# A mixture-of-experts kernel: input rows loaded in their natural order, and homes instead of a ring for the mixed tiles

## The chip, the cores and the metric

The kernel runs on one core of a Trainium2 chip. The metric is the device time of one execution in microseconds (us). The core has five engines that work at the same time and signal each other by semaphores: TensorE (PE, matrix products; its clock is granted at 2.4 or 1.2 GHz, printed as 1.00 or 0.50), VectorE (DVE), ScalarE (ACT), GpSimd (POOL) and SyncE (SP), which here only issues transfers. Transfers (DMAs) are carried by 16 DMA engines between device memory (DRAM) and the on-chip memory SBUF with its 128 partitions. PE writes its results to PSUM, a second on-chip memory of eight banks.

## The reference

```python
# x (64, 32, 512), cond_128 (64, 128)
h = gelu(embedding @ W0 + b0); h = gelu(h @ W1 + b1)
att = softmax(h @ W2 + b2)                                   # (64, 8)
agg_w = einsum('bk,koi->boi', att, weight[..., 0])           # one 32 x 32 matrix per batch item
agg_b = att @ bias_k
xm = einsum('boi,bih->boh', agg_w, x) + agg_b[:, :, None]    # "mixed" rows
xt = xm.reshape(-1, 512)                                     # 2048 tokens of 512
scores = softmax(xt @ router_w + router_b) + router_bias     # 16 experts in 4 groups
# keep the best 2 groups, then the best 2 experts of a token: gate (2048, 16)
for each expert: y += gate * ((silu(xt @ w1 + b1) * (xt @ w2 + b2)) @ w3 + b3)
z = (silu(xt @ sw1 + sb1) * (xt @ sw2 + sb2)) @ sw3 + sb3    # shared expert
return x + y + z
```

## The kernel before

The 2048 tokens are 16 tiles of 128 (`NT`), in four groups of four tiles (`NG`, `GT`). A tile is four batch items of 32 channels.

**Loading and mixing.** SP loads x group by group (L343 to L349). The four batch items of tile r of a group are put side by side in the same 32 partitions (block r), so that one group is four transfers of 256 KB, each to 32 partitions. The first two groups go to `x_early`, the other two to `late_region` (`x_late`). Behind them comes `shared_pack` (1536 KB, L353). PE mixes a group by 16 small products (L614) into four PSUM banks, one for each tile; ACT adds the bias and copies tile t to SBUF (L829), SP stores it to the DRAM tensor `xt_rows` (L358), PE transposes it (L628), and DVE copies the transposed tile to `xT` (L987). From `xT` come the router's logits (`chunk_logits`, `logits`) and the parts into which x and the shared weights are split for the shared expert's products (ACT L836, DVE L993, POOL L460).

**The ring.** The mixed tiles share four places in `xt_sb` (`RING`). Before ACT writes tile t, from tile 4 on, it waits until tile t-4 has been stored and transposed (L827, L828). ACT alternates from tile 2 on between the copy of a mixed tile and the copy of a part.

**Experts.** The weights of the 16 experts (768 KB each) go to 16 places in `wexp`. Places 8 to 11 are issued behind the four stores of a group (L362), 12 to 15 right after (L364). Then x of the first two groups is loaded a second time, in natural order (L366), because the output is added up in `x_early`; then the expert biases (`ebias`, L368), and places 0 to 7 (L376), which lie over the split parts and so wait for the shared expert's products (`up_done`).

**Routing and dispatch.** DVE works out the gates and the sorted places of all tokens (L1006 to L1139). POOL gathers rows of `xt_rows` by index (L487), tile by tile of 128 rows of one expert. Before its first step on an expert's tile PE waits for all expert weights: `half_loaded[0]` and `half_loaded[1]` (L769, L770). Then come some 34 such steps, each with products, a scatter to `expert_rows` and the next gather; at the end the expert rows are loaded back, scaled and added, and the output is stored.

SP issues its transfers in the order of the program and waits in that order too; all of them stand in one queue (q1 on the page), POOL's indirect ones in another (q0).

Of the kernel before, what the change touches and what calls it, by code (L numbers as in the profile page):

```python
# [19 lines left out]
def adaln_moe_ffn(nc, x, cond_pack, mix_pack, router_pack, shared_pack, expert_pack, expert_bias, down_bias, out):  # L20
# [38 lines left out]
    with ctx:  # L59
# [51 lines left out]
        xt_ring = xt_sb[:, :].rearrange("p (r d) -> p r d", d=DIM)  # L111
# [29 lines left out]
        mixes = psum[:, 4:8, :].rearrange("p g n -> p (g n)").rearrange("p (o j g r q) -> p r g q o j", o=BPT, g=NG, r=BPT, q=BPT)  # L141
        mixes_bias = psum[:, 3, 0:BS].rearrange("p (t r) -> p r t", r=BPT)
# [34 lines left out]
        mix_bias = sb("mix_bias", [P, NT])  # L177
        rev_e = sb("rev_e", [P, E])
# [47 lines left out]
        x_natural_loaded = sem("x_natural_loaded")  # L226
        xt_done = sem("xt_done")
        xt_ready = sem("xt_ready")
        xt_stored = [sem(f"xt_stored{r}") for r in range(RING)]
# [65 lines left out]

        def gs_of(g):
            return (gs_first, gs_second, gs_third, gs_last)[g]
# [42 lines left out]
        def _(sp):  # L340
            sp.dma_start(cond_in, cond_pack).then_inc(cond_loaded, 16)
            sp.dma_start(mix_w.rearrange("k j m -> k (j m)"), mix_pack).then_inc(mix_loaded, 16)
            for g in range(NG):  # L343
                dst = x_early[:, g * GT:(g + 1) * GT, :] if g < EARLY else \
                    x_late[:, (g - EARLY) * GT:(g - EARLY + 1) * GT, :]
                for r in range(BPT):
                    first = (g * BPT + r) * BPT
                    sp.dma_start(dst[r * IN_C:(r + 1) * IN_C], x[first:first + BPT].rearrange("q i d -> i q d")
                                 ).then_inc(x_loaded[g], 16)  # L349
                if g == 0:  # L350
                    sp.dma_start(router_sb[:, :], router_pack).then_inc(router_loaded, 16)
                    sp.dma_start(b3_sum, down_bias).then_inc(b3_loaded, 16)
# [3 lines left out]
            for t in range(NT):  # L356
                sp.wait_ge(xt_ready, t + 1)
                sp.dma_start(xt_dram[t * P:(t + 1) * P, :], xt_ring[:, t % RING, :]  # L358
                             ).then_inc(xt_stored[t % RING], 16)
                if t % GT == GT - 1:  # L360
                    place = HALF + t // GT
                    sp.dma_start(wexp[:, place, :], expert_pack[place]).then_inc(half_loaded[0], 16)  # L362
            for place in range(HALF + NG, E):
                sp.dma_start(wexp[:, place, :], expert_pack[place]).then_inc(half_loaded[0], 16)  # L364
            for g in range(EARLY):
                sp.dma_start(x_early[:, g * GT:(g + 1) * GT, :], group_of_x(g)).then_inc(x_natural_loaded, 16)  # L366
            sp.wait_ge(b3_ready, 1)
            sp.dma_start(ebias_flat, expert_bias.to_broadcast([P, E * 2 * INTER])).then_inc(half_loaded[0], 16)  # L368

# [28 lines left out]
        def _(pool):  # L398
# [58 lines left out]
            for u in (0, 1, W, 2, W + 1, 3, W + 2, W + 3, *range(GT, W)):  # L457
# [3 lines left out]
            pool.wait_ge(xtT_done, NT)  # L461
            for r in range(RING):
                pool.wait_ge(xt_stored[r], 16 * (NT // RING))
# [15 lines left out]
            pool.wait_ge(tables_ready, 1)  # L479

# [69 lines left out]
        def _(pe):  # L550
# [52 lines left out]
            for s in range(NT):  # L603
                if s % GT == 0:
                    g = s // GT
                    pe.wait_ge(x_loaded[g], 16 * BPT)
# [10 lines left out]
                if s % GT == 1 and s > GT:  # L617
                    chunk_logits(s // GT - 1)
                if s % GT == GT - 1 and s > GT:
# [7 lines left out]
                for c in range(C):  # L627
                    last = nc.tensor.transpose(psum[:, 5 + s % 2, c * P:(c + 1) * P],  # L628
                                               xt_ring[:, s % RING, c * P:(c + 1) * P], ident[:, :])
# [175 lines left out]
        def _(act):  # L805
# [11 lines left out]
            for r in range(BPT):  # L817
                rows = slice(r * IN_C, (r + 1) * IN_C)
                nc.scalar.activation(mix_bias[rows, :], mixes_bias[rows, r], ACT.Copy).then_inc(bias_copied, 1)
            for g in range(NG):  # L820
                copy_mixes(lambda dst, src: nc.scalar.activation(dst, src, ACT.Copy), g, BPT - 1
                           ).then_inc(mix_copied_too, 1)
            act.wait_ge(bias_copied, BPT)
            for t in range(NT):
                act.wait_ge(xt_done, t + 1)
                if t >= RING:
                    act.wait_ge(xt_stored[t % RING], 16 * (t // RING))  # L827
                    act.wait_ge(xtT_done, t - RING + 1)  # L828
                nc.scalar.activation(xt_ring[:, t % RING, :], psum[:, t % GT, :], ACT.Identity,  # L829
                                     bias=mix_bias[:, t:t + 1]).then_inc(xt_ready, 1)  # L830

                if 2 <= t < 2 + EARLY * GT:
                    u = t - 2
                    act.wait_ge(xT_ready, u + 1)
                    whole, part, _ = split_of(u)
                    nc.scalar.activation(part, whole, ACT.Copy).then_inc(part_ready, 1)  # L836
# [10 lines left out]
            act.wait_ge(xtT_done, NT)  # L847
            for r in range(RING):
                act.wait_ge(xt_stored[r], 16 * (NT // RING))
# [88 lines left out]
        def _(dve):  # L938
# [27 lines left out]
            for g in range(NG):  # L966
                for r in range(BPT - 1):
# [13 lines left out]
            for t in range(NT):  # L981
                if t % GT == 1 and t > GT:
                    copy_chunk_logits(t // GT - 1)
                dve.wait_ge(xtT_done, t + 1)
                if t == (NG - 1) * GT:
                    dve.wait_ge(mix_copied, NG)
                V.tensor_copy(xT[:, t // GT, :, (t % GT) * P:(t % GT + 1) * P],  # L987
                              psum[:, 5 + t % 2, :].rearrange("p (c n) -> p c n", c=C)).then_inc(xT_ready, 1)
                if t % 2 == 1 and 1 < t < GT * 2 + 2:
                    if t == 3:  # L990
                        dve.wait_ge(shared_loaded, 16)
                    whole, part, _ = split_of(EARLY * GT + t // 2 - 1)
# [133 lines left out]
            def shared_sum(g, tiles=range(GT)):  # L1126
                dve.wait_ge(*((x_natural_loaded, 16 * EARLY) if g < EARLY else
                              (x_again_loaded, 16 * (NT - EARLY * GT))))
# [157 lines left out]
```

## Time and profile before

| | us |
|---|---|
| median of 3 runs | 256.04 |
| lowest, highest | 254.58, 256.28 |
| the profiled execution, its own time | 257.06 |
| its span (first to last instruction) | 255.3 |

```profile
PE 231.4 (91%) x1179; PEld 151.0 (59%) x1180; DVE 130.2 (51%) x273; ACT 77.0 (30%) x173; POOL 107.5 (42%) x127
PE   7875078899999989999999999999999999999994
PEclk9957556999999999999999999999999999999999
DMA  6999994899997937965545544355454221999974
```

The first line gives busy time, share of the span and number of instructions of each engine. The others cut the span into 40 slices of 6.4 us: the busy share of PE in tenths, its granted clock in tenths of full speed, and the mean busy share of the 16 DMA engines.

### The profile page before, as it was taken

Reading aid. Unit: us, or ns where it says so; the run is one execution under the profiler, and the core shown is the slowest. Engines: PE = TensorE matmul, PEld = TensorE weight load, DVE = VectorE, ACT = ScalarE, POOL = GpSimd, SP = SyncE. Lnnn points to the kernel's source line nnn. Section 1 sums busy time; section 2 is a strip of 40 time slices with the busy share of each in tenths; the row PEclk is TensorE's granted clock in tenths of the full one; section 3 lists DMA queues with packets and bytes.
Section 4 is the critical chain, followed back from the end, with each engine's and each line's share of the span. In section 5 each row is a group of like instructions: output and inputs, shape, how many; then the busy total and the mean of one; then the engine's idle time right before and its main releaser. Section 6 shows DMA issues by size and latency. Waiting matters only on the chain.

```text
span 255.3 us, 4083 instructions
## 1 busy us (share of the span) xinstructions
PE 231.4 (91%) x1179; PEld 151.0 (59%) x1180; DVE 130.2 (51%) x273; ACT 77.0 (30%) x173; POOL 107.5 (42%) x127
## 2 busy tenths in 40 slices
PE   7875078899999989999999999999999999999994
PEld 7741044468875346667777777777776754444441
DVE  0372043558999978433343333333324321079995
ACT  3351063503147200333333333343433332100220
POOL 5088035640030245456666666666466331000080
PEclk9957556999999999999999999999999999999999
DMA  6999994899997937965545544355454221999974
GB/s 204 200 224 224 310 365 149 302 352 399 425 403 286 425 143 227 352 205 164 167 164 164 164 128 160 140 171 171 134 188 143 93 93 66 336 387 387 395 303 164
DMA packets 22091, 60.50 MB, mean 237 GB/s; under 512 B 2645, under 2 KB 2901, under 8 KB 21820
## 3 DMA queue, kind: packets, MB, share of 16 engines
q1 hardware_dynamic: 16476, 42.48, 48.5%
q0 software_dynamic: 5600, 17.83, 21.1%
q8 instruction: 8, 0.13, 0.2%
q14 instruction: 7, 0.06, 0.1%
HBM read 43.52 MB, written 17.30 MB: 238 GB/s over the span
## 4 chain that ended last, share of the span: by engine, by line
PE 71%; DVE 14%; issue 7%; DMA 5%; ACT 2%; DVEq 1%; POOL 0%; SPq 0%; POOLq 0%; ACTq 0%
PE psum L552 59%; PE psum L721 6%; PE psum L628 4%; DVE x_early L1211 4%; DMA wexp<-expert_rows 3%; DVE xT L1211 2%; PE psum L734 2%; ACT xt_sb L829 2%; DVE xT L947 1%; DVE xt_sb L1211 1%; DMA expert_rows<-late_region,to_slot 1%; DVE x_early L947 1%; DVE xT L987 1%; DVE r L1167 1%; DVE xt_sb L947 1%
## 5 line engine op out<-in xcount | busy, mean ns | idle before, releaser
L552 PE MATMUL psum<-wexp,r 128*128 x272 | 68.5, 381 | 0.4 <-DVE r L1167 0.2
L552 PEld LDWEIGHTS psum<-wexp,r 128*128 128x128 f32 x272 | 48.5, 190 | 22.9 <-issue 16.8
L947 DVE TENSOR_TENSOR r<-psum,ebias 128x256 f32<-128x256 f32 x34 | 14.4, 425 | 65.2 <-PE psum L552 64.1
L493 POOL DMA_INDIRECT expert_rows<-late_region,to_row x33 | 33.4, 1011 | 33.5 <-ACT late_region L890 24.7
L487 POOL DMA_INDIRECT late_region<-xt_rows,from_row x36 | 35.3, 980 | 17.9 <-issue 10.0
L552 PE MATMUL psum<-wexp,xt_sb 128*128 x68 | 34.8, 594 | 0.0
L552 PE MATMUL psum<-xT,shared_sb 128*128 128x512 f32 x64 | 28.0, 593 | 0.0
L884 ACT ACTIVATE r<-r 128x128 f32<-128x128 f32 x34 | 10.6, 311 | 56.2 <-DVE r L947 51.6
L628 PE MATMUL psum<-ident,xt_sb 128*128 128x128 f32 x64 | 13.3, 356 | 14.2 <-ACT xt_sb L829 14.1
L890 ACT ACTIVATE late_region<-psum 128x512 f32<-128x512 f32 x34 | 20.3, 598 | 15.3 <-issue 9.6
L1167 DVE COPY r<-psum 128x512 f32<-128x512 f32 x36 | 24.5, 681 | 0.2 <-PE psum L721 0.2
L628 PEld LDWEIGHTS psum<-ident,xt_sb 128*128 128x128 f32 x64 | 9.7, 186 | 24.4 <-ACT xt_sb L829 24.0
L552 PE MATMUL psum<-x_split,w_split 128*128 128x512 f32 x96 | 22.9, 394 | 0.0
L721 PE MATMUL psum<-ident,late_region 128*128 128x128 f32 x144 | 21.6, 273 | 0.9 <-DMA late_region<-xt_rows,from_row 0.9
L721 PEld LDWEIGHTS psum<-ident,late_region 128*128 128x128 f32 x144 | 17.9, 141 | 5.4 <-issue 1.9
L552 PEld LDWEIGHTS psum<-xT,shared_sb 128*128 128x128 f32 x64 | 12.0, 190 | 15.4 <-issue 14.6
L552 PEld LDWEIGHTS psum<-x_split,w_split 128*128 128x128 f32 x96 | 17.7, 188 | 4.4 <-issue 0.8
L987 DVE COPY xT<-psum 128x512 f32<-128x512 f32 x16 | 10.9, 689 | 11.3 <-PE psum L628 11.3
L829 ACT ACTIVATE xt_sb<-psum,mix_bias 128x512 f32<-128x512 f32 x16 | 10.3, 685 | 20.8 <-issue 12.4
L545 POOL TENSOR_TENSOR xt_sb<-xt_sb,wexp 128x512 f32<-128x512 f32 x2 | 3.0, 1528 | 28.3 <-ACT wexp L934 28.3
L880 ACT ACTIVATE xt_sb<-psum 128x128 f32<-128x128 f32 x34 | 9.4, 278 | 15.5 <-PE psum L734 8.9
L1211 DVE SCALAR_TENSOR_TENSOR x_early<-wexp,tops,x_early 128x512 f32<-128x512 f32 x16 | 10.9, 749 | 1.5 <-DMA wexp<-expert_rows 1.5
(177 smaller groups left out, 266.9 us busy)
## 6 DMA issues: line engine op xcount, KB each, us to landing
wexp<-expert_pack SPq DMA_DIRECT2D x16, 768.0 KB, 8.7
wexp<-expert_rows SPq DMA_DIRECT2D x8, 1024.0 KB, 13.8
xt_rows<-xt_sb SPq DMA_DIRECT2D x16, 256.0 KB, 2.6
x_early<-x SPq DMA_DIRECT2D x8, 256.0 KB, 8.5
late_region<-x SPq DMA_DIRECT2D x8, 256.0 KB, 14.4
x_early<-x SPq DMA_DIRECT2D x2, 1024.0 KB, 13.9
ebias<-expert_bias SPq DMA_DIRECT2D x1, 2048.0 KB, 19.1
out_dram<-x_early SPq DMA_DIRECT2D x8, 256.0 KB, 8.8
```

The costliest lines, as they stand in the source:

```text
L487: nc.gpsimd.indirect_dma_start(out=xg[:, i % RING, :], out_offset=None, in_=xt_dram[:, :], in_offset=bass.IndirectOffsetOnAxis(ap=from_row ...
L493: nc.gpsimd.indirect_dma_start(out=y_dram[:, :], out_offset=bass.IndirectOffsetOnAxis(ap=rows_of.bitcast(U32), axis=0), in_=y_sb[:, slot, ...
L552: return nc.tensor.matmul(dst, lhsT, rhs, start=start, stop=stop)
L628: last = nc.tensor.transpose(psum[:, 5 + s % 2, c * P:(c + 1) * P], xt_ring[:, s % RING, c * P:(c + 1) * P], ident[:, :])
L721: last = nc.tensor.transpose(psum[:, b, c * P:(c + 1) * P], xg[:, slot, c * P:(c + 1) * P], ident[:, :])
L829: nc.scalar.activation(xt_ring[:, t % RING, :], psum[:, t % GT, :], ACT.Identity, bias=mix_bias[:, t:t + 1]).then_inc(xt_ready, 1)
L884: nc.scalar.activation(s_sb[:, b, :], h_sb[:, b, 0, :], ACT.Silu).then_inc(s_ready, 1)
L890: nc.scalar.activation(y_sb[:, slot, :], psum[:, 6 + b, :], ACT.Copy).then_inc(y_ready, 1)
L947: return nc.vector.tensor_tensor(dst, a, b, op)
L987: V.tensor_copy(xT[:, t // GT, :, (t % GT) * P:(t % GT + 1) * P], psum[:, 5 + t % 2, :].rearrange("p (c n) -> p c n", c=C)).then_inc(xT_re ...
L1167: V.tensor_copy(xgT[:, b], psum[:, b, :].rearrange("p (c n) -> p c n", c=C)).then_inc(xgT_ready, 1)
L1211: ins = V.scalar_tensor_tensor(out=acc_tile(t), in0=rows_k[:, g, k, t % GT, :], scalar=tops[:, k, t:t + 1], in1=acc_tile(t), op0=ALU.mult, ...
```

## The change

x is loaded in natural order: a group is one transfer of 1 MB, row p of a tile in partition p. The mixing products are the same instructions on the same operands' shapes, but block r of tile q of a group now meets block q of tile r: the mixed tile r holds item r of each of the four natural tiles. The copies to `xT` and the stores to `xt_rows` put the rows back in order: DVE's copy writes four blocks of 32 columns, and a store writes four blocks of 32 rows that lie 128 rows apart in DRAM.

The ring is gone. Tiles 0 to 3 stay in `xt_sb`; tiles 4 to 15 lie in places 12 to 15 of `wexp`, three to a place. The weights of such a place are loaded when its three tiles are stored and transposed. x isn't loaded a second time. Two smaller moves: of the copies of the mixing matrices DVE does 8 and ACT 8 (before 12 and 4), and ACT copies four mixed tiles in a row and then four parts. `chunk_logits` and `logits` stand one step earlier in PE's program.

```diff
-                for r in range(BPT):
-                    first = (g * BPT + r) * BPT
-                    sp.dma_start(dst[r * IN_C:(r + 1) * IN_C], x[first:first + BPT].rearrange("q i d -> i q d")
-                                 ).then_inc(x_loaded[g], 16)
+                sp.dma_start(dst, group_of_x(g)).then_inc(x_loaded[g], 16)
...
             for t in range(NT):
                 sp.wait_ge(xt_ready, t + 1)
-                sp.dma_start(xt_dram[t * P:(t + 1) * P, :], xt_ring[:, t % RING, :]
-                             ).then_inc(xt_stored[t % RING], 16)
+                g, r = divmod(t, GT)
+                sp.dma_start(xt_dram[g * GN:(g + 1) * GN, :].rearrange("(q r o) d -> r q o d", q=BPT, r=BPT)[r],
+                             xt_tile(t)).then_inc(xt_stored[home_of(t)], 16)
...
-            for place in range(HALF + NG, E):
+            def load_over_xt(h):
+                first, end = XT_HOMES[h]
+                place = XT_PLACE + h - 1
+                sp.wait_ge(xt_stored[h], 16 * (end - first))
+                sp.wait_ge(xtT_done, end)
                 sp.dma_start(wexp[:, place, :], expert_pack[place]).then_inc(half_loaded[0], 16)
-            for g in range(EARLY):
-                sp.dma_start(x_early[:, g * GT:(g + 1) * GT, :], group_of_x(g)).then_inc(x_natural_loaded, 16)
+
+            for h in (1, 2, 3):
+                load_over_xt(h)
             sp.wait_ge(b3_ready, 1)
             sp.dma_start(ebias_flat, expert_bias.to_broadcast([P, E * 2 * INTER])).then_inc(half_loaded[0], 16)
+
+            load_over_xt(4)
...
             pool.wait_ge(tables_ready, 1)
+            for h, (first, end) in enumerate(XT_HOMES):
+                pool.wait_ge(xt_stored[h], 16 * (end - first))
...
-            for t in range(NT):
-                act.wait_ge(xt_done, t + 1)
-                if t >= RING:
-                    act.wait_ge(xt_stored[t % RING], 16 * (t // RING))
-                    act.wait_ge(xtT_done, t - RING + 1)
-                nc.scalar.activation(xt_ring[:, t % RING, :], psum[:, t % GT, :], ACT.Identity,
-                                     bias=mix_bias[:, t:t + 1]).then_inc(xt_ready, 1)
+            for g in range(NG):
+                for t in range(g * GT, (g + 1) * GT):
+                    act.wait_ge(xt_done, t + 1)
+                    nc.scalar.activation(xt_tile(t), psum[:, t % GT, :], ACT.Identity,
+                                         bias=mix_bias[:, t:t + 1]).then_inc(xt_ready, 1)
+                if 1 <= g <= EARLY:
+                    act.wait_ge(xT_ready, g * GT)
+                    for u in range((g - 1) * GT, g * GT):
+                        whole, part, _ = split_of(u)
+                        nc.scalar.activation(part, whole, ACT.Copy).then_inc(part_ready, 1)
...
-                V.tensor_copy(xT[:, t // GT, :, (t % GT) * P:(t % GT + 1) * P],
-                              psum[:, 5 + t % 2, :].rearrange("p (c n) -> p c n", c=C)).then_inc(xT_ready, 1)
+                V.tensor_copy(xT[:, t // GT, :, :].rearrange("p c (q r o) -> p r c q o", q=BPT, r=BPT)[:, t % GT],
+                              psum[:, 5 + t % 2, :].rearrange("p (c q o) -> p c q o", c=C, q=BPT)
+                              ).then_inc(xT_ready, 1)
```

On SP, at the start of the program, before (the shape is that of the written side, slowest dimension first; `x4` is four such transfers):

```order
L342 DMA xT<-mix_pack 128x1152
L348 DMA x_early<-x 32x4x512 x4
L351 DMA router_sb<-router_pack 128x164
L352 DMA ebias<-down_bias 102x512
L348 DMA x_early<-x 32x4x512 x4
L348 DMA late_region<-x 32x4x512 x8
L353 DMA shared_sb<-shared_pack 128x3072
L358 DMA xt_rows<-xt_sb 128x512 x4
L362 DMA wexp<-expert_pack 128x1536
```

And the same place on SP of the change:

```order
L350 DMA xT<-mix_pack 128x1152
L354 DMA x_early<-x 128x4x512
L356 DMA router_sb<-router_pack 128x164
L357 DMA ebias<-down_bias 102x512
L354 DMA x_early<-x 128x4x512
L354 DMA late_region<-x 128x4x512 x2
L358 DMA shared_sb<-shared_pack 128x3072
L364 DMA xt_rows<-xt_sb 4x32x512 x4
L368 DMA wexp<-expert_pack 128x1536
```

Sixteen transfers of x have become four, and a store of a mixed tile is written as 4x32x512 where it was 128x512.

Further on in SP's program, from the last group's stores to the first places of the experts, before:

```order
L358 DMA xt_rows<-xt_sb 128x512 [waits xt_ready] x4
L362 DMA wexp<-expert_pack 128x1536
L364 DMA wexp<-expert_pack 128x1536 x4
L366 DMA x_early<-x 128x4x512 x2
L368 DMA ebias<-expert_bias 128x4096 [waits b3_ready]
L376 DMA wexp<-expert_pack 128x1536 [waits up_done]
L376 DMA wexp<-expert_pack 128x1536
L376 DMA wexp<-expert_pack 128x1536 [waits up_done]
L376 DMA wexp<-expert_pack 128x1536 x5
```

And of the change:

```order
L364 DMA xt_rows<-wexp 4x32x512 [waits xt_ready] x4
L368 DMA wexp<-expert_pack 128x1536
L374 DMA wexp<-expert_pack 128x1536 [waits xtT_done,xt_stored1]
L374 DMA wexp<-expert_pack 128x1536 [waits xtT_done,xt_stored2]
L374 DMA wexp<-expert_pack 128x1536 [waits xtT_done,xt_stored3]
L379 DMA ebias<-expert_bias 128x4096 [waits b3_ready]
L374 DMA wexp<-expert_pack 128x1536 [waits xtT_done,xt_stored4]
L389 DMA wexp<-expert_pack 128x1536 [waits up_done]
L389 DMA wexp<-expert_pack 128x1536
L389 DMA wexp<-expert_pack 128x1536 [waits up_done]
L389 DMA wexp<-expert_pack 128x1536 x5
```

Four expert loads now wait for stores, the second load of x is gone, and all eight places 0 to 7 stand behind the load that waits for the last store.

## Rows read from the trace of the kernel before

**Rows 1.** Chain that ended last, in order: start us, us, what.

```profile
20.74 2.00 PE psum L552 x32
22.74 9.74 issue
32.48 0.70 ACT xt_sb L829
...
40.56 2.10 PE psum L552 x32
...
47.56 1.24 PE psum L552 x32
...
53.61 0.70 DVE xT L987
```

**Rows 2.** Transfers and waits of the ring: first store, shared weights, ACT.

```profile
L358 SPq DMA_DIRECT2D xt_rows<-xt_sb x1: 348/348/348, 15.9 to 15.9; - x1
...
DMA to landing us min/median/max: 16.5/16.5/16.5
...
L353 SPq DMA_DIRECT2D shared_sb<-shared_pack x1: 1247/1247/1247, 10.5 to 10.5; - x1
...
DMA to landing us min/median/max: 21.2/21.2/21.2
...
ACT xt_sb L829 <- issue: 12.4, 1, 12.4
```

**Rows 3.** Stretches: PE, PEld, DVE, ACT, POOL busy; granted clock; DMA share; GB/s.

```profile
2.00:28.00 26.00, 17.59 (x195) 12.65 (x194) 8.72 (x23) 7.75 (x21) 13.12 (x28) 0.76 1.06 225
...
28.00:32.00 4.00, 0.00 (x0) 0.00 (x0) 0.21 (x1) 0.00 (x0) 0.00 (x0) 0.50 0.96 393
...
80.00:90.00 10.00, 9.27 (x30) 3.98 (x29) 9.82 (x11) 4.37 (x11) 2.06 (x1) 1.00 1.00 414
...
218.00:236.00 18.00, 18.00 (x43) 7.96 (x42) 11.45 (x17) 1.38 (x2) 0.00 (x0) 1.00 1.04 386
```

**Rows 4.** The same view, stretches chosen by PE's granted clock.

```profile
26.00:42.00 16.00, 8.78 (x64) 5.21 (x64) 4.46 (x8) 4.61 (x8) 5.34 (x5) 0.50 0.87 315
43.00:54.00 11.00, 9.64 (x99) 6.12 (x99) 6.58 (x11) 5.57 (x10) 6.23 (x6) 1.00 0.79 273
```

**Rows 5.** Chain before the first expert step, in order.

```profile
98.63 0.61 DVE r L1167
99.24 0.14 issue
99.38 1.99 PE psum L552 x8
```

**Rows 6.** Transfers of the page: queue, number, KB each, median us to landing.

```profile
wexp<-expert_pack SPq DMA_DIRECT2D x16, 768.0 KB, 8.7
...
xt_rows<-xt_sb SPq DMA_DIRECT2D x16, 256.0 KB, 2.6
...
ebias<-expert_bias SPq DMA_DIRECT2D x1, 2048.0 KB, 19.1
```

**Rows 7.** Last two expert loads, issues of SP, POOL's first gather.

```profile
L376 SPq DMA_DIRECT2D wexp<-expert_pack x2: 448/466/485, 80.2 to 80.7; - x2
...
DMA to landing us min/median/max: 9.8/10.5/11.2
...
66.97 14.24 SPq L376 DMA_DIRECT2D wexp<-expert_pack  x8
...
92.51 1.20 POOL L487 DMA_INDIRECT late_region<-xt_rows,from_row  x1 [2.86 <-DVE from_row L1139]
```

**Rows 8.** One store with nothing else in the queue; the first transfer of all.

```profile
L358 SPq DMA_DIRECT2D xt_rows<-xt_sb x1: 319/319/319, 43.4 to 43.4; - x1
...
DMA to landing us min/median/max: 2.0/2.0/2.0
...
L341 SPq DMA_DIRECT2D xT<-cond_pack x1: 383/383/383, 0.8 to 0.8; - x1
...
DMA to landing us min/median/max: 2.4/2.4/2.4
```

**Rows 9.** Instructions in order of time around the first mixing products.

```profile
11.68 1.54 DVE L311 COPY r<-psum 32x128 f32<-32x128 f32 x4 [2.79 <-PE psum L552]
11.68 0.78 ACT L819 ACTIVATE mix_bias<-psum 32x16 f32<-32x16 f32 x4 [3.98 <-PE psum L552]
12.37 1.07 ACT L821 ACTIVATE r<-psum 32x128 f32<-32x128 f32 x4
...
12.92 1.13 PE L552 MATMUL psum<-x_early,r 32*32 32x512 f32 x11 [1.28 <-DVE r L311]
```

## What the change does to the time, forecast from the trace

> **What bounds the kernel now.** I read the chain that ended last first. From 54 us on it is PE nearly without a break up to the closing adds, and the change leaves that part's instructions alone. The one hole is early: PE ends the mixing products of the second group at 22.74, and nothing on the chain works until ACT copies tile 4 at 32.48 [rows 1]. ACT itself had waited 12.4 us there [rows 2]. The view names no releaser, so I looked for what lands then. Tile 4 takes tile 0's place in the ring, so ACT needs tile 0's store. That was issued at 15.9 and landed 16.5 us later, at 32.4 [rows 2]. It stood in SP's queue behind the shared weights, which were issued at 10.5 and landed at 31.7 [rows 2]. So the hole is the ring's wait for a store behind 6 MB of loads.
>
> Why the loads take so long is in the stretches. While x is loaded in blocks of 32 partitions the DMA engines are full (share 1.06) but move only 225 GB/s; as soon as only the shared weights are left, 393 [rows 3]. Loads of 2 KB rows to 128 partitions, late in the kernel, run at 386, and expert loads at 414 [rows 3].
>
> The hole has a second cost. PE stands at the 1.2 GHz level from 26 to 42 us and at 2.4 GHz from 43 on [rows 4]. A group of four tiles took 40.56 to 47.56 = 7.0 us, the last one 47.56 to 53.6 = 6.0, but the cold one 2.0 us of mixing plus 32.48 to 40.56, 10.1 us [rows 1].
>
> The next point where PE meets the DMAs is the first expert step. It started at 99.38, behind DVE's copy [rows 5], and needs all 16 expert loads. The last of these was issued at 80.7 and landed 11.2 us later, at 91.9 [rows 7]: 7 us to spare. This is where I look for the answer.
>
> **The compute side, part by part.** The first mixing product waited for the copies of the mixing matrices [rows 9]. DVE now does two of 0.39 us for the first group instead of three, but ACT does its four bias copies (0.78) and then two of 0.27 instead of one [rows 9]: ready at about 13.0 instead of 12.9. Both still finish before the first transposes, so this is worth 0 to 0.4 us. The second group's products start at about 20.5 as before. From there the hole of 9.7 us is gone, whatever else happens, since neither a store nor the queue stands before ACT. If PE stays at 1.2 GHz, three groups take 10.1 us each and the stage ends at 20.5 + 30.3 = 50.8 instead of 53.6: 2.8 us gained. If it is warm they take 6.0 each and it ends at 38.6: 15 us gained. ACT's four copies in a row and DVE's blocked copies keep their element counts, and POOL's splits are wanted only after the stage; I cost these at nothing, with 0.4 us as their bound if the blocked write runs slower on DVE. The chain from there to the expert step is moved bodily, so PE would be ready for it between 84 and 97 us.
>
> **The DMA side.** Loads of x go from 225 to 386 GB/s, and the second load of x (2.1 MB, 5.4 us at 386) goes. Against this stands the store. It was 128 rows; now its outermost dimension is four blocks of 32 rows. The trace has no such transfer, so I bound it. The nearest row for a change of shape alone is the load of x, where the same 256 KB in 32-partition form cost 1.16 us instead of 0.68 with full engines [rows 3]; nothing in the new instruction offers a finer cut than its outermost 4.
>
> The Trainium skill, page DMA: Bandwidth & Descriptors, section Why a DMA increments its semaphore by 16 and not by 1, says that a DMA uses the largest number of engines up to 16 that divides the outermost counts of both its sides, the lowest-numbered ones on this queue. For 4 and 128 that is four engines, the same four for every store; by the count of partitions alone it would have stayed 16. No row here shows it.
>
> Now those four engines' work until the last expert load, since every full-width load ends when its slowest engine does. First loads without x (1.06 MB) 2.7 us; x, 4.19 MB at 386, 10.9; shared weights, 1.57 MB at 414, 3.8; 16 stores at 2.72, 43.5; 16 expert loads of 0.786 MB at 414, 1.9 each, 30.4; ebias, 2.1 MB, 5.1 (sizes: [rows 6]); and the six gathers that POOL can issue before the first step, 0.68 each, 4.1, which share the engines. Together 100.5 us. The first transfer is issued at 0.8 and lands 2.4 us later, and a lone store lands in 2.0 of which 0.68 is data [rows 8]; so data starts near 1.5 and a landing adds 1.3. That makes 103.3. The same reckoning gives 29.9 for the shared weights before, where 31.7 was seen, so it is rather low; I add 0.7: **104.0**. (With the stores over all 16 engines the sum is 67.9, and the loads are done when up_done allows, long before they are needed.)
>
> The four engines are never idle in it: their queue holds loads until 19, then four times 10.9 us of stores and 1.9 of an expert, to 70. Tile 15's store lands at 69.5 and frees the load of place 15, behind which places 0 to 7 wait on SP; the engines have place 12 to 14 and ebias queued until then. POOL's gathers wait for all stores: before, the first went out at 92.5 [rows 7], now at 77.5 at the earliest, so these waits are just covered. If that cover went, a store later than 77.5 would hold back POOL, but not the expert loads.
>
> So PE is ready by 97 at the latest and waits for weights until 104.0. A first register read adds 0.5: start at 104.5 instead of 99.38, 5.1 us later. By then PE has idled for 7 to 20 us. Before, it worked from 33.2 to 42 or 43 at the low level after such a pause [rows 1, 4]; half of these 9.4 us would be lost, 4.7, if it took as long, and nothing if the steps hide it. I take 2.5. The change then costs 7.6 us of the path. After the first step the instructions, the queue's contents and the end are those of before. Against the profiled span of 255.3 us that is 262.9. The profiled run's own time (257.06) is 1.0 above the median, so I count from the median: 256.04 + 7.6 = **263.6 us**.
>
> **The rivals.** *The stores stay spread over 16 engines* (the other side): then only the compute side counts. Its place is the first mixing stage, its price 15 us if PE gets warm, 2.8 if not. PE stayed warm through the last group, which had no hole before it, so I take 14: 242 us. It decides as follows: with n engines to a store the sum is 57.0 + 43.5 x 4/n + 3.5; up to n = 4 it ends after 99.4, from n = 5 (95.3) on it ends before. For it speaks that the lone store now is wide; against it the outermost 4. *The queue just fits:* four engines, but a store needs at most 2.4 us, since four may each go faster than a sixteenth of 386. Then the loads end at 98.9, the gain and the loss cancel, and with 0 to 2.5 us of cold clock the time is 256 to 258.5. *The change does not do what it says:* the hole at 22.74 was something other than the ring and stays. Against it speaks that 32.4 and 32.48 coincide; the time would still be that of the DMA sum, so it shifts nothing while stores are narrow, and gives 256 where they are wide.
>
> **How the numbers follow.** Stores on four engines and over 1% slower: 0.68; the fit: 0.17; wide stores, 242 us or down to 253: 0.12; the hole stays with wide stores: 0.03. A measurement of this kernel can tell about 1% from no change, 253.5 to 258.6 us. Hence faster 0.12, same 0.20, slower 0.68. Within the likeliest case: without the added 0.7 and without cold clock +4.4; with all the 1.8 missed in the shared weights and the full cold loss +10.9; 260.4 to 267. The range takes in the fit too: 255 to 268; it leaves out the wide stores.
>
> **What will show it.** The second group's products end near 22.5 and ACT copies tile 4 at once; the shared weights land near 21; a lone store lands in about 4 us instead of 2.0; the last places land near 104; a hole opens in PE of 7 to 20 us before the first expert step, the largest of the kernel, released by the expert loads; the clock row shows 0.5 in it. The prediction is wrong if a store lands in 2 us, if PE starts the expert steps before 99, or if a store on four engines is much shorter than 2.7 us.

## The result and the profile after

| | us |
|---|---|
| before, median of 4 runs (lowest, highest) | 255.31 (254.47, 256.28) |
| after, median of 4 runs (lowest, highest) | 263.88 (263.12, 264.37) |
| ratio after/before, 95% interval | 1.033 [1.028, 1.039] |
| the profiled execution of after: its own time, its span | 263.12, 261.4 |

The changed kernel is 3.3% slower, 8.6 us; 263.6 us was forecast. Ratios, and the median of the kernel with the ring put back, leave out executions in the chip's slower state (over 1.5% above the fastest of the same kernel).

The page of after, the same four lines as shown of before, and what the DMA engines moved in each slice (a slice is 6.5 us here):

```profile
PE 229.8 (88%) x1179; PEld 150.9 (58%) x1180; DVE 130.7 (50%) x269; ACT 78.9 (30%) x177; POOL 107.3 (41%) x127
PE   7879999999982500999999999999999999999994
PEclk9957999999999755799999999999999999999999
DMA  7995453526999996144455535444445322899974
GB/s 200 333 405 213 163 171 125 191 106 240 433 423 406 413 403 243 58 135 150 159 179 167 162 129 157 156 160 161 161 161 169 112 85 82 306 386 387 395 294 161
```

PE's hole in the fifth slice is gone and a new one stands in slices 13 to 16. The DMA row has changed more: from the fourth slice to the tenth the engines are 20 to 60% busy, where they were nearly full in most of them before; from slice 11 to 15 they are full.

The chain of after (start us, us, what), at the places of [rows 1] and [rows 5]:

```profile
20.55 2.10 PE psum L566 x32
...
22.68 2.42 ACT wexp L842 x4
...
25.76 1.29 POOL x_split L473
...
33.85 2.51 POOL w_split L473 x2
...
40.34 0.44 DVE late_region L958
...
73.65 1.53 PE psum L566 x32
...
76.41 7.46 DMA late_region<-xt_rows,from_row
...
88.86 0.69 DVE r L1179
89.55 15.27 issue
104.82 3.46 PE psum L566 x8
...
109.80 0.30 PE psum L748
```

ACT copies tile 4 at 22.68, where it stood still until 32.48 before. The start of the router's work (L958) comes 17.0 us earlier than in before, where DVE's timeline has it here:

```profile
57.33 0.42 DVE L947 TENSOR_TENSOR late_region<-psum,router_sb 128x256 f32<-128x256 f32 x1 [1.16 <-PE psum L552]
```

Of these 17.0 us, 16.1 are still there at PE's next piece of 32 products (73.65, in before 89.75). The first gather then takes 7.46 us, amid expert loads (the DMA share is 1.02 from 80 to 90 us; later gathers land in 3.3 us), and PE is ready at 89.55, 9.8 us earlier than in before. There it stops for 15.27 us and starts the first expert step at 104.82 instead of 99.38 [rows 5]: 5.4 us later.

What it waits for is seen on SP. SP's issues in order of time (start us, us, transfer, count):

```profile
21.63 2.42 SPq L368 DMA_DIRECT2D wexp<-expert_pack  x1
24.09 9.85 SPq L364 DMA_DIRECT2D xt_rows<-wexp  x4
...
36.44 9.83 SPq L364 DMA_DIRECT2D xt_rows<-wexp  x4
...
47.33 11.31 SPq L364 DMA_DIRECT2D xt_rows<-wexp  x4
...
61.22 1.78 SPq L374 DMA_DIRECT2D wexp<-expert_pack  x3
63.05 1.09 SPq L379 DMA_DIRECT2D ebias<-expert_bias  x1
69.52 0.33 SPq L374 DMA_DIRECT2D wexp<-expert_pack  x1
69.90 11.12 SPq L389 DMA_DIRECT2D wexp<-expert_pack  x8
```

Four stores hold SP for 9.85 us, 2.46 each, although issuing one takes 0.32 us in a queue that has room [rows 8]. The stretches of after (columns as in [rows 3]) show what the engines do meanwhile, and in the hole:

```profile
28.00:33.00 5.00, 4.92 (x70) 2.95 (x64) 4.76 (x8) 4.54 (x9) 5.00 (x5) 1.00 0.26 104
...
52.00:57.00 5.00, 5.00 (x24) 3.98 (x23) 4.79 (x13) 1.03 (x2) 0.49 (x1) 1.00 0.28 107
...
92.00:98.00 6.00, 0.00 (x0) 0.00 (x0) 0.00 (x0) 0.00 (x0) 0.00 (x0) 0.50 1.02 402
```

0.26 of 16 engines is 4.2 engines, and they move 104 GB/s. That is four engines at 26 GB/s each, what a sixteenth of 402 to 414 GB/s is. The store runs on four engines, and while it does SP gets nothing else out. The expert loads, which would fill the other twelve, wait their turn in SP's program: the last eight are issued from 69.9 on, where the same kernel with wide stores (the first experiment) issues them from 50.64 on. The rule of the Trainium skill that the prediction quotes (DMA: Bandwidth & Descriptors) gives four engines for counts 4 and 128; the trace agrees, 0.26.

That they are the same four each time shows at the end of the hole, when the last store has been done for over 30 us (place 15's load, which waited for it, was issued at 69.52) and only loads to 128 partitions are left:

```profile
101.50:107.00 5.50, 2.18 (x5) 1.83 (x6) 0.00 (x0) 0.00 (x0) 0.00 (x0) 0.50 0.26 99
```

Twelve engines are done at about 101.5. Four are behind and work on until 107, through the first step. In the kernel with wide stores the engines fall idle together (share 1.04 from 73 to 74 us, 0.00 from 75 on). By the DMA view the last expert load of the changed kernel lands at 102.9 (issued at 77.6, 25.3 us to landing).

### The profile page after: what moved, and what is told of

Same layout as the page of the kernel before. It is cut to its first block, busy times and chain, and to the rows that moved or that the text cites. A ratio compares the mean times of both kernels' runs of the same rounds, so it can differ in the third digit from the quotient of the medians.

```text
span 261.4 us, 4058 instructions
## 1 busy us (share of the span) xinstructions
PE 229.8 (88%) x1179; PEld 150.9 (58%) x1180; DVE 130.7 (50%) x269; ACT 78.9 (30%) x177; POOL 107.3 (41%) x127
## 4 chain that ended last, share of the span: by engine, by line
PE 62%; DVE 17%; issue 9%; POOL 4%; ACT 3%; DMA 3%; DVEq 0%; POOLq 0%
PE psum L566 53%; PE psum L735 6%; DVE late_region L958 6%; DMA late_region<-xt_rows,from_row 3%; DVE xT L1223 3%; POOL w_split L473 2%; POOL x_split L473 2%; PE psum L748 1%; PE psum L642 1%; ACT r L836 1%; DVE r L958 1%; DVE xT L958 1%; ACT wexp L842 1%; DVE xt_sb L1223 1%; DVE xt_sb L958 0%
## 5 line engine op out<-in xcount | busy, mean ns | idle before, releaser
L566 PE MATMUL psum<-wexp,r 128*128 x272 | 69.8, 387 | 16.4 <-issue 16.3
L566 PEld LDWEIGHTS psum<-wexp,r 128*128 128x128 f32 x272 | 49.6, 194 | 39.3 <-issue 32.8
L958 DVE TENSOR_TENSOR r<-psum,ebias 128x256 f32<-128x256 f32 x34 | 14.4, 425 | 82.4 <-PE psum L566 82.4
L559 POOL TENSOR_TENSOR xt_sb<-xt_sb,wexp 128x512 f32<-128x512 f32 x2 | 3.2, 1597 | 27.9 <-ACT wexp L945 27.9
L473 POOL TENSOR_TENSOR x_split<-xT,x_split 128x512 fp32r<-128x512 f32 x8 | 10.7, 1358 | 5.8 <-ACT x_split L848 5.8
L566 PEld LDWEIGHTS psum<-wexp,xt_sb 128*128 128x128 f32 x68 | 10.3, 191 | 0.5 <-issue 0.4
L958 DVE TENSOR_TENSOR r<-r 128x128 f32<-128x128 f32 x34 | 9.6, 284 | 0.0
## 6 DMA issues: line engine op xcount, KB each, us to landing
wexp<-expert_pack SPq DMA_DIRECT2D x16, 768.0 KB, 13.4
```

The costliest lines, as they stand in the source:

```text
L473: T.tensor_tensor(rest, whole, part, ALU.subtract).then_inc(split_ready, 1)
L566: return nc.tensor.matmul(dst, lhsT, rhs, start=start, stop=stop)
L958: return nc.vector.tensor_tensor(dst, a, b, op)
```

## The experiments

All medians below are compared with runs of before on the same chip in the same series: 254.99 us for the first four kernels, 255.43 for the next four, 254.84 for the last three.

### Are the stores the loss?

The changed kernel with stores of 128 whole rows. Tiles then lie in the order of the mixing, so DVE swaps two pairs of bits of the gathered row numbers (four more short instructions):

```diff
-                sp.dma_start(xt_dram[g * GN:(g + 1) * GN, :].rearrange("(q r o) d -> r q o d", q=BPT, r=BPT)[r],
-                             xt_tile(t)).then_inc(xt_stored[home_of(t)], 16)
+                sp.dma_start(xt_dram[t * P:(t + 1) * P, :], xt_tile(t)).then_inc(xt_stored[home_of(t)], 16)
```

> The change with one part undone: a mixed tile is stored as it lies, 128 rows in one piece (128x512 instead of 4x32x512), and DVE swaps two bit fields of the gather's row numbers instead (four more instructions of 0.2 us). Natural loads and homes stay. Theory (the narrow store is what costs): the loads are no longer late, the routing chain already stands 16 us earlier in the changed kernel, so the first expert step starts near 84 us and the time is about 240 us. Rival (SP's waits for the homes, place 15 and places 0 to 7 behind the last store, delay the expert loads whatever the store's shape): first step at 100 or later, 258 us or more.

Measured: 240.96 us (240.44 to 241.49), 0.945 [0.941, 0.948]. SP's timeline, then the first step in the chain:

```profile
28.99 2.61 SPq L364 DMA_DIRECT2D xt_rows<-wexp  x4
```

```profile
84.62 1.99 PE psum L565 x8
```

Four stores hold SP for 2.6 us instead of 9.85, and the first step starts 20.2 us earlier than in the changed kernel. The form of the store, with the swap that belongs to it, separates 5.5% faster from 3.3% slower: 22.9 us between the two medians.

The same idea without the swap: per group four stores, one for each block of 32 partitions, each of 4 x 32 rows with the outermost count 32 (the waits for stored tiles then go by groups):

```diff
-            for t in range(NT):
-                sp.wait_ge(xt_ready, t + 1)
+            for g in range(NG):
+                sp.wait_ge(xt_ready, (g + 1) * GT)
...
+                for q in range(BPT):
+                    sp.dma_start(xt_dram[g * GN + q * P:g * GN + (q + 1) * P, :].rearrange("(r o) d -> o r d", r=BPT),
+                                 tiles[q * IN_C:(q + 1) * IN_C]).then_inc(xt_stored[g], 16)
```

> The change with stores cut the other way: four stores a group, each one block of 32 partitions over the four tiles, written as 32x4x512; the gather's row numbers are untouched. Theory (what counts is the outermost number of the store, here 32; a 32-partition transfer moves 225 GB/s, 1.16 us each, 18.6 us in all instead of 43.5): the loads are done near 79 us, before PE wants them, first step at 83 to 84 us, about 240 us. Rival (any store that reorders rows is slow, or the homes' waits are the cause): 258 us or more.

Measured: 240.22 us (239.97 to 240.55), 0.942 [0.9385, 0.945]; the chain has the first step at 83.53. This is the fastest kernel of the study, 15 us below before, with the row order in DRAM unchanged.

### How much does one store cost?

Four more stores into a spare tensor, behind the second group's, that nobody reads (the index work waits for them so that they are inside the measured part). Once in the changed kernel's form, once as 128 whole rows:

```diff
+                    if g == 1:
+                        for u in range(GT):
+                            sp.dma_start(spare_dram[0:GN, :].rearrange("(q r o) d -> r q o d", q=BPT, r=BPT)[u], x_early[:, u, :]).then_inc(spare_stored, 16)
```

> The change with four more stores of 256 KB in the form 4x32x512 to a DRAM tensor that nobody reads, issued on SP behind place 9's load. Theory (four engines carry them and are full until the last expert load): four times 2.5 us, first step 10 us later, about 274 us. Rival (the loads are late because SP waits, the engines have room): less than 3 us more.

> The same with the four more stores in the form 128x512, same bytes. Theory: four times 0.65 us on every engine, first step 2.6 us later, about 266.5 us. Rival (bytes count, not the form): the same as the four narrow ones.

Measured: four narrow ones 274.90 us (2 runs, 274.85 and 274.94), four wide ones 269.97 us (269.43, 270.51). The first steps stand at 115.77 and 110.69, 10.95 and 5.9 us later than the changed kernel's. The narrow ones hold SP for 9.51 us:

```profile
37.45 9.51 SPq L373 DMA_DIRECT2D spare_rows<-x_early  x4
```

10.95 us for four are 2.74 each, but 1.0 of it was there before the first extra store: SP's first expert load stood at 22.65, in the changed kernel at 21.63. In the profiles of the five kernels that are alike up to there it lies between 21.6 and 23.3. Without this 1.0 a narrow store costs 2.5 us on the path, what it holds SP for; 2.72 was forecast.

The four wide ones are a miss: 5.9 instead of the expected 2.6. SP's timeline shows that issuing them takes 2.81 us, and that the four narrow stores behind them take 12.57 instead of 9.83 us:

```profile
36.81 2.81 SPq L373 DMA_DIRECT2D spare_rows<-x_early  x4
39.67 12.57 SPq L366 DMA_DIRECT2D xt_rows<-wexp  x4
```

SP is done with the group at 52.24 instead of 46.27, 6.0 us late, and as late at place 15's load (75.46 instead of 69.52). The wide stores' own data should take four engines 2.7 us (4 x 0.68). The stretches show where a part of the rest lies. In order, the kernel with four more narrow stores and the one with four more wide ones:

```profile
48.00:54.00 6.00, 6.00 (x28) 4.99 (x27) 5.62 (x15) 0.69 (x1) 0.00 (x0) 1.00 0.26 102
```

```profile
48.00:54.00 6.00, 6.00 (x28) 4.99 (x27) 5.59 (x14) 0.69 (x1) 0.00 (x0) 1.00 0.25 73
```

Four engines are busy throughout in both, but with the wide stores queued they move 73 GB/s instead of 102. By my estimate that is 1.7 us of their work (6 us x 29/102). So they didn't stand idle for SP, they were slower for a while. Why stays open.

### Is it the new loads, the homes, or the stores alone?

Only the store's form (and the swap of row numbers) put into the kernel before:

> The kernel before with the narrow store alone: a mixed tile is stored as 4x32x512 to permuted rows, and DVE swaps the row numbers of the gather as in e1_wide_stores; loads of 32 partitions, the ring and the second load of x stay. Theory: the four engines' work until the last expert load is about 110 us, the ring waits for slow stores too; first step near 113 us, 268 to 273 us. Rival (a narrow store is no burden by itself): 256 to 257 us.

Measured: 275.8 us (2 runs, 275.6 and 276.0), some 20 us more than before; the first step at 119.26. Both are misses: I had expected 268 to 273 us and a step at 113, from the sum of the DMA engines' work. The chain shows why that was too little:

```profile
52.52 11.32 DMA xt_rows<-xt_sb
...
63.92 0.70 ACT xt_sb L831
...
73.39 0.44 DVE late_region L949
```

With the ring, ACT needs the store of tile t-4 before it writes tile t. A group can't be mixed faster than its four stores and the expert load behind them leave the queue, about 12 us (SP's expert loads start at 31.53, 43.53, 55.69 and 67.73). The router's work starts at 73.39 instead of 57.33, and all that follows with it. In this kernel the narrow stores lie on PE's path, in the changed kernel only on the weights' path. So the homes protect the changed kernel from a part of its own stores' cost.

Only the homes put into the kernel before (loads of x and stores as they were; places 12 to 15 loaded when their tiles are stored):

```diff
-                if t >= RING:
-                    act.wait_ge(xt_stored[t % RING], 16 * (t // RING))
-                    act.wait_ge(xtT_done, t - RING + 1)
-                nc.scalar.activation(xt_ring[:, t % RING, :], psum[:, t % GT, :], ACT.Identity,
+                nc.scalar.activation(xt_tile(t), psum[:, t % GT, :], ACT.Identity,
```

> The kernel before with the homes alone: no ring, places 12 to 15 loaded when their tiles are stored; x still loaded in blocks of 32 partitions, stores 128x512, second load of x kept. Rival (the ring was the hole, as the forecast reads it): the hole goes, the stage ends 9.7 to 15 us earlier, 241 to 246 us. Theory now (there is a second lock: DVE waits for the shared weights before its copy of tile 4, and they land at 31.7): the hole stays but for tiles 4 and 5, 1 to 3 us gained, 252 to 254 us.

Measured: 254.66 us (10 runs), 1.000 [0.997, 1.003]. The 1 to 3 us that I had expected to gain don't show. This overturns a sentence of the prediction, that the hole is the ring's wait and goes whatever else happens. The timeline, first ACT, then DVE:

```profile
22.77 0.69 ACT L838 ACTIVATE wexp<-psum,mix_bias 128x512 f32<-128x512 f32 x1 [2.64 <-PE psum L564]
...
31.55 0.43 DVE L1001 CAST w_split<-shared_sb 128x512 fp32r<-128x512 f32 x1 [10.05 <-DMA shared_sb<-shared_pack]
31.90 0.68 DVE L995 COPY xT<-psum 128x512 f32<-128x512 f32 x1
```

ACT now copies tile 4 at 22.77, as wanted. But DVE has the split of the shared weights ahead of its copy of transposed tile 4, and those weights land at 31.5. PE stands again, behind DVE. Both waits ended within a microsecond of each other (31.7 and 32.4 in before), and the one that ended last hid the other.

So the next pair: the two-lock theory says that homes together with late splits open the hole, and late splits alone don't. The edit is the order of DVE's splits (and POOL's order of work that follows from it), as the changed kernel has it:

```diff
-                if t % 2 == 1 and 1 < t < GT * 2 + 2:
-                    if t == 3:
+                if t % 2 == 1 and t >= EARLY * GT:
+                    if t == EARLY * GT + 1:
```

> The kernel before with two edits: a home of its own for each mixed tile (no ring), and VectorE's splits of the shared weights put behind the copies of tiles 4 to 7 as the changed kernel has them. The loads of x stay as they were (225 GB/s), and so do the wide stores. Theory, two locks on one hole: ACT waited for tile 0's store, VectorE for the shared weights; homes alone moved only one and gave 254.7. With both off TensorE's idle stretch near 22.7 us closes, the first expert step starts some 10 us earlier than 99.4 unless the DMA queue's bytes end later than that, and the time is 241 to 246. Rival, the load order of x is what gave the gain: loads still land late, the time stays 253 to 256.

> The kernel before with VectorE's splits moved as in the run beside it, but the ring of four homes kept. Theory, two locks: the ring alone holds the hole too, ACT waits for tile 0's store, and the time stays 253 to 256. Rival, VectorE's wait for the shared weights was the only lock that mattered: 241 to 246, as the run beside it.

Measured: both edits 246.69 us (246.42 to 246.84), 0.967 [0.9605, 0.9735], 0.7 above the expected 241 to 246. Late splits alone 259.36 us (259.04 to 260.54), 1.018 [1.011, 1.025]. The chains of the two, in this order:

```profile
20.75 1.99 PE psum L564 x32
...
22.76 0.69 ACT wexp L838
```

```profile
21.91 1.24 PE psum L552 x32
23.14 10.00 issue
33.15 0.69 ACT xt_sb L829
```

With both edits the hole is gone, with the ring kept it is there in full. Two locks, shown from both sides: each edit alone brings nothing or a loss, together they bring 8 us. That the late splits alone are some 4 us slower than before, where I expected no change, is a miss. In the profiled run its first mixing copies started 1.3 us later (DVE at 12.97 instead of 11.68, ahead of the moved splits), its first step 2.7 us later (102.08). The cause stays open.

### What is the ring worth once the stores are wide?

The first experiment's kernel with the ring put back (loads in natural order, wide stores):

> Like e1_wide_stores (natural loads, wide stores, swapped row numbers), but with the ring of four places back and the expert loads of places 12 to 15 issued at once; ACT waits for the ring as before. Theory (the hole at 22.7 us came from slow loads ahead of the first store, not from the ring as such): tile 0's store lands near 22 us, when ACT wants its place, so the time is within 1.5 us of e1_wide_stores, about 240 us. Rival (the homes are what removes the hole): some 10 us more than e1_wide_stores, about 250 us.

Measured: 243.02 us (3 runs, 242.21 to 245.17), 0.952 [0.947, 0.956]: 2.1 us more than with homes, a small miss against "within 1.5". Each of the three is above each run with homes (at most 241.49), but they are few, and the two intervals touch. ACT's timeline, then the chain's first step:

```profile
24.50 2.56 ACT L839 ACTIVATE xt_sb<-psum,mix_bias 128x512 f32<-128x512 f32 x4 [6.52 <-DMA xt_rows<-xt_sb]
```

```profile
88.24 1.99 PE psum L560 x8
```

Tile 0's store lands at 24.4, near 2 us after ACT was wanted. This pause shows in the clock, too: the page's row begins `9957589`, with a second fall in the fifth slice, where the kernel with homes has `9955999`. In this profile, that of the slowest of the three runs, the first step comes 3.6 us later than with homes.

### What does the cold clock cost?

PE kept busy in the hole by products against the identity that nobody reads, in the changed kernel:

```diff
             pe.wait_ge(half_loaded[0], 16 * (HALF + 1))
             pe.wait_ge(half_loaded[1], 16 * HALF)
...
+            pe.wait_ge(z_ready, GT)
+            keep_warm(110)
```

(The two added lines stand ahead of the two waits; the second kernel has 60 in place of 110. A call is two products, so 110 calls are 220 products, where the expectation below speaks of 110.)

> The change with 110 products of the identity with itself put on PE in front of its wait for the expert loads, into a PSUM bank that is no longer read; they take about 14 us of the 16 us hole. Theory (the first step's 3.46 us instead of 1.99 is the 1.2 GHz level after the hole): 1.5 us less than the changed kernel, about 262.4 us. With the forecast's 2.5 us: 261.4. Rival (the first step is slow for another reason): no change, 263.9.

> The changed kernel with 60 calls of its own helper keep_warm (two products each against the identity, read by nobody) in TensorE's idle stretch ahead of the first expert step. The run with 110 calls took 24.73 us for them (225 ns a call), so 60 should take 13.5 us and end near 103.3 us, before the step's last wait (104.8 in the changed kernel). Everything else is unchanged. If the cold clock at the step's start costs what the last runs put it at (4.98 us from the step's start to the first full-speed mixing product against 3.51, so 1.5 us), the time is 263.9 - 1.5 = 262.4. By the forecast's 2.5 us it is 261.4. If the clock is no part of the loss, 263.9. The granted clock in the 10 us before the step should be 1.00.

Measured: 110 calls 270.89 us (269.54 to 273.03), since they took 24.7 us and not 14 and themselves delayed the step to 113.06; mis-sized. 60 calls: 262.78 us (261.69 to 264.67), 1.0315 [1.025, 1.038] against the changed kernel's 1.033 [1.028, 1.039]. The medians differ by 1.1 us, which the intervals can't tell apart. The trace can. Chain and stretch around the first step, with 60 calls:

```profile
105.25 1.99 PE psum L566 x8
...
108.76 0.30 PE psum L748
```

```profile
88.00:104.00 16.00, 15.26 (x126) 14.55 (x124) 1.38 (x2) 0.00 (x0) 0.94 (x1) 0.94 0.91 359
```

and the changed kernel's stretch (its chain is shown above):

```profile
104.00:108.00 4.00, 3.18 (x8) 2.62 (x9) 0.00 (x0) 0.00 (x0) 0.00 (x0) 0.52 0.21 81
```

From the step's start to the product of L748 it is 3.51 us warm and 109.80 - 104.82 = 4.98 cold; in the kernel before, where PE works up to the step, it is 3.51 as well (99.38 to 102.89). The granted clock in the stretch before is 0.94 warm and 0.50 in the hole of the changed kernel, and 0.52 in its first 4 us of work. So the cold start costs 1.5 us. The whole rest of the kernel agrees: from the step on it is 155.2 us with 60 calls and 156.6 in the changed kernel.

### The pieces together

The router's start is DVE's first work on the logits, the first step as in [rows 5]; both from the traces.

| kernel | router's start | first step | between | time, us |
|---|---|---|---|---|
| before | 57.33 | 99.38 | 42.05 | 255.3 |
| homes alone | 54.50 | 96.59 | 42.09 | 254.7 |
| homes, late splits | 47.52 | 89.59 | 42.07 | 246.7 |
| late splits alone | 60.02 | 102.08 | 42.06 | 259.4 |
| all, wide stores | 41.00 | 84.62 | 43.62 | 241.0 |
| all, block stores | 40.46 | 83.53 | 43.07 | 240.2 |
| wide stores, ring | 45.31 | 88.24 | 42.93 | 243.0 |
| the change | 40.34 | 104.82 | 64.48 | 263.9 |
| before, narrow stores | 73.39 | 119.26 | 45.87 | 275.8 |

Where PE waits for no weights, the stretch between is 42.1 us in the kernels that load x as before, and 42.9 to 43.6 in those that load it in natural order. The swap of row numbers doesn't explain the difference: block stores go without it (43.07), the ring put back has it (42.93). The 45.87 of the last row is not explained either. From the step on all kernels need nearly the same time (155.9 in before, 155.1 with wide stores, 156.6 in the change). So a kernel's time follows from two numbers: when the router starts, and when the last weights land. The rest of the change with wide stores (x in natural order and loaded once, copies in rows of four) is worth about 6 us (246.7 to 241.0), the two locks 8, and the narrow stores cost 23.

## Why the prediction was right

The mechanism was the forecast one: PE gains at its old hole, stores on four engines make the expert loads late, and a new hole opens ahead of the first expert step, longer than the gain. Several terms were off, and that they cancel to 0.3 us is luck.

**The hole.** The mechanism forecast at its place happened: group-2 products end at 22.65 (forecast 22.5), ACT follows at once. The reason was half of the truth. "The hole of 9.7 us is gone, whatever else happens" holds for this change, which also moves DVE's splits and loads the shared weights sooner; homes alone left it there. I had found a releaser whose time fitted (32.4 and 32.48) and stopped looking, with the second landing, at 31.7, in the same paragraph. "Neither a store nor the queue stands before ACT" is right, but PE waits for DVE as well.

**The mixing stage.** Warm or cold (15 or 2.8 us gained) was left open; it was warm, the router starts 17.0 us earlier. POOL's splits, which I had costed at nothing because they are wanted only later, stand in the chain from 25.76 to 36.36; yet the router starts 17.0 us earlier, 2 us more than the warm case forecast. PE was ready for the step at 89.55, within the 84 to 97.

**The first mixing copies.** ACT's copies of the mixing matrices took 0.39 to 0.40 us each, not 0.27, and its last of the first group came at 13.4 instead of 13.0. PE's first mixing products began at 13.53 instead of 12.92 [rows 9]. After's timeline:

```profile
12.60 3.25 ACT L836 ACTIVATE r<-psum 32x128 f32<-32x128 f32 x8
...
13.53 2.02 PE L566 MATMUL psum<-x_early,r 32*32 32x512 f32 x32 [1.76 <-ACT r L836]
```

The forecast was a gain of 0 to 0.4 us; it was a loss of 0.6 there, and the second group's products still started at 20.55, as forecast.

**The store.** Four engines, shown by the share of 0.26 and by the wide stores' 23 us. The size was nearly right: 2.72 forecast, 2.46 held on SP, 2.5 on the path for each extra one.

**The sum.** Its result, PE at 104.5, came within 0.3 us (104.82), with errors that cancel. The shared weights landed at 23.4; the sum gives 20.2, the list of signs 21 (+3.2). Three expert loads stand ahead of tile 15's store. Two of them held SP for 2.42 us instead of 1.9; the third held it for 0.96, but the stores behind it 1.5 longer than those of a group before (+1.6 in all). Sixteen stores at 2.46 make 39.4 instead of 43.5 (-4.1). Together about +0.7, and so tile 15's store, forecast to free place 15 at 69.5, did so at 69.52. No one of these terms was right by itself.

After it the last expert load landed at 102.9, 1.1 us ahead of the forecast 104.0. The step followed 1.9 us later and not 0.5. The prediction calls that 0.5 a register read. No run shows it: with 110 calls PE goes from the last one to the step without a pause. What fills the 1.9 us is open.

The miss at the shared weights could have been seen. The prediction's own check, 29.9 against 31.7 seen, counts the first loads at 225 GB/s. With the 2.7 us that the sum has for them it gives 27.9, and so 3.8 us are missing and not 1.8.

The landing of a lone store, forecast at 4 us, can't be read from the changed kernel: the views give no landing for its stores.

**The cold clock.** Mechanism right (0.50 in the hole), the term too large: 2.5 forecast, 1.5 measured, in the lower half of its bounds of 0 to 4.7. With 5.4 us for the later start and 1.5 for the clock the path lost 6.9 us, where 7.6 was forecast. Between the two medians the loss is 8.6. Between the two profiled executions it is 6.1 (own times 263.12 and 257.06): that of before lies 1.7 us above its median and that of after 0.8 below. The forecast, counted from a median of 256.04, hit 263.9 to 0.3 us; closer than its terms deserve, since single executions scatter by more than that.

**The rivals.** Wide stores were put at 242; such a kernel runs at 241.0. The fit (2.4 us a store) was close to what SP shows, and yet the step waited until 104.82, because the shared weights and the expert loads between the stores took longer than forecast. "The hole stays" did not happen in the changed kernel; with homes alone it did.

## What to carry over

Count a DMA's engines from the outermost count of both sides: a rearranged store whose outermost count is 4 runs on four engines, and with a queue behind it, it holds the issuing engine for its whole service. Turn the store so that 32 or more rows stand outermost, or change the index that reads it. When a hole has one releaser whose time fits, look for a second whose time is nearly the same: removing the last lock alone may bring nothing.

## What the runs showed of the hardware that I hadn't expected

- A transfer on few engines costs the queue and not only those engines: SP was held for 2.46 us for each narrow store (0.65 for a wide one in the same place), so twelve engines stood idle with work left in SP's program (share 0.26 to 0.28 in the two stretches shown).
- Four wide stores amid the narrow ones cost 5.9 us, where their data should take 2.7: the four engines stayed busy (share 0.25) but moved 73 GB/s instead of 102 for 6 us. Why is open; that an added transfer costs only its bytes did not hold here.
- Engines that are behind stay behind: over 30 us after the last narrow store was done (by 69.5), full-width loads still ended 5.5 us later on four engines than on the other twelve (share 0.26 from 101.5 to 107).
- A call of two products against the identity took 225 ns (24.73 us for 110), with PE at 2.4 GHz.
- A gather of 128 rows (256 KB) landed in 3.2 to 3.4 us when little else moved, and in up to 8.4 us amid expert loads: a queue of its own does not shield it from the engines' load.
